# Graph network over an 8192 by 8192 adjacency: which sweep counts the non-zeros

### What is the reference?

```python
deg = jnp.maximum((adj != 0).astype(jnp.float32).sum(-1), 1.0) ** -0.5
h = relu(layernorm(x));  z = h
for k in range(2):
    z = tanh(concat([adj @ z, z], axis=1) @ W0[k])
x = x + z
h = relu(layernorm(x))
x = x + relu((h - deg[:, None] * (adj @ h)) @ W1 + b)
```

### What does the change do?

In the first sweep the count used to take the blocks on and below the diagonal (36 blocks), and in the second those above it (28). Now the first sweep counts every block of rows 1 to 7 and block (0, 0), 57 blocks, and the second only the 7 blocks of row 0 right of the diagonal, in its last step. All other counts in the second sweep go. The order of the loads, TensorE's program, the ring and the number of counted tiles stay.

```diff
     def is_counted(key):
         sweep, row, col = key
-        return col <= row if sweep == 0 else col > row
+        if row == 0:
+            return col == 0 if sweep == 0 else col > 0
+        return sweep == 0
...
-            count((1, LAST - 1, LAST))
             y_and_norm(LAST)
             norm_last(NB)
-            count((1, LAST - 2, LAST))
             take_counts(LAST)
             x2_sum(LAST - 1)
             y_and_norm(LAST - 1)
             norm_last(NB + 1)
             take_counts(LAST - 1)
             take_column(LAST, LAST)
-            count((1, LAST - 3, LAST))
-            count((1, LAST - 2, LAST - 1))
             for row in range(LAST - 2, 0, -1):
-                if row == LAST - 3:
-                    count((1, row, row + 2))
-                    count((1, row, row + 1))
-                elif row < LAST - 3:
-                    for col in range(LAST, row, -1):
-                        count((1, row, col))
                 x2_sum(row)
                 y_and_norm(row)
```

### What did one profiled run look like?

One profiled execution on the slowest core, in us unless ns is written; L12 is line 12 of the kernel. 1 busy time (PEld: TensorE's weight loads), 2 busy tenths in 40 slices (PEclk: granted clock), 3 DMA queues, 4 the chain that ended last, 5 costly groups with the idle time before them and its releaser, 6 DMA issues.

```text
span 1424.0 us, 12094 instructions
## 1 busy us (share of the span) xinstructions
PE 1402.0 (98%) x4944; PEld 554.7 (39%) x4944; DVE 756.4 (53%) x755; ACT 70.9 (5%) x118; POOL 37.6 (3%) x25
## 2 busy tenths in 40 slices
PE   6999999999999999999999999999999999999998
PEld 3433333433433343444433443434434443333333
DVE  5222533635915657829934663936826924644234
ACT  2200000000000000000001001000000000000000
POOL 2100000000000000000000000000000000000020
PEclk9999999999999999999999999999999999999999
DMA  9999999999979987957956999999999989999998
GB/s 367 420 421 421 421 422 421 422 419 423 421 294 415 396 369 306 421 217 324 383 210 253 421 400 372 388 346 423 356 366 422 397 323 423 421 422 420 400 422 339
DMA packets 77143, 542.07 MB, mean 381 GB/s; under 512 B 9376, under 2 KB 9632, under 8 KB 11552
## 3 DMA queue, kind: packets, MB, share of 16 engines
q1 hardware_dynamic: 76176, 541.10, 93.3%
q10 hardware_dynamic: 912, 0.20, 0.1%
HBM read 539.16 MB, written 2.10 MB: 380 GB/s over the span
## 4 chain that ended last, share of the span: by engine, by line
PE 93%; DMA 6%; DVE 0%; ACT 0%; issue 0%; POOL 0%; POOLq 0%
PE acc L217 60%; PE side L217 28%; DMA ring<-in_adj 6%; PE prod L275 2%; PE turned L269 1%; PE side L299 1%; PE acc L308 0%; PE acc L381 0%; DMA xres<-in_x 0%; PE prod L284 0%; PE side L308 0%; ACT cat L693 0%; POOL rstd L765 0%; DVE centred L498 0%; DVE pre L500 0%
## 5 line engine op out<-in xcount | busy, mean ns | idle before, releaser
L217 PE MATMUL acc<-ring,cat 128*128 128x512 f32 (+1 forms) x2752 | 914.2, 594 | 5.0 <-DMA ring<-in_adj 3.0
L524 DVE SCALAR_TENSOR_TENSOR tally<-ring,tally 128x1024 uint8<-128x1024 f32 x504 | 617.4, 1225 | 107.5 <-DMA ring<-in_adj 75.8
L217 PEld LDWEIGHTS acc<-ring,cat 128*128 128x128 f32 (+1 forms) x2752 | 362.5, 165 | 533.2 <-issue 520.5
L217 PE MATMUL side<-ring,cat 128*64 128x512 f32 (+1 forms) x1696 | 425.1, 595 | 1.1 <-DMA ring<-in_adj 1.1
L217 PEld LDWEIGHTS side<-ring,cat 128*64 128x64 f32 (+1 forms) x1696 | 143.4, 144 | 256.4 <-issue 252.6
L569 DVE TENSOR_TENSOR partial<-partial,side 128x512 f32<-128x512 f32 x34 | 23.4, 687 | 152.9 <-PE side L217 152.9
L521 DVE TENSOR_SCALAR tally<-ring 128x1024 uint8<-128x1024 f32 x8 | 5.6, 694 | 120.2 <-DMA ring<-in_adj 120.1
L765 POOL TENSOR_TENSOR rstd<-var,minus_half 128x8 f32<-128x8 f32 x16 | 26.2, 1638 | 1316.3 <-DVE var L504 1316.3
L547 DVE TENSOR_TENSOR pre<-acc,partial 64x512 f32<-64x512 f32 x14 | 9.7, 690 | 83.5 <-PE acc L217 83.3
L538 DVE TENSOR_TENSOR pre<-acc,partial 64x512 f32<-64x512 f32 x12 | 8.3, 688 | 79.5 <-PE acc L217 79.3
L721 ACT ACTIVATE act_t<-pre 128x512 f32<-128x512 f32 x8 | 5.0, 629 | 533.7 <-DVE pre L538 533.7
(11 more groups left out here) (62 smaller groups left out, 179.9 us busy)
## 6 DMA issues: line engine op xcount, KB each, us to landing
ring<-in_adj SPq DMA_DIRECT2D x512, 1024.0 KB, 13.1
xres<-in_x SPq DMA_DIRECT2D x8, 256.0 KB, 16.0
out<-xres SPq DMA_DIRECT2D x7, 256.0 KB, 17.5
out<-xres SPq DMA_DIRECT2D x2, 128.0 KB, 1.7
w<-in_w ACTq DMA_DIRECT2D x6, 16.0 KB, 8.8
w<-in_w ACTq DMA_DIRECT2D x2, 32.0 KB, 7.8
bias<-in_b ACTq DMA_DIRECT2D x1, 32.0 KB, 12.6
```

The lines of the kernel that those rows point to most:

```text
L217: return nc.tensor.matmul(out, weights, ring[:, n % RING, s, half * HALF:(half + 1) * HALF], start=start, stop=False, skip_group_check=True)
L524: nc.vector.scalar_tensor_tensor(out=tally[:, row], in0=tile_in, scalar=0.0, in1=tally[:, row], op0=ALU.not_equal, op1=ALU.add).then_inc(c ...
```

### How fast was the old version?

| | before |
|---|---|
| median of 3 runs | 1425.26 us (1425.13 to 1425.81) |
| time of the profiled execution | 1425.84 us |
| its span | 1424.0 us |
| PE busy | 1402.0 us (98%) |
| DVE busy | 756.4 us (53%) |
| counting, L524: 504 operations | 617.4 us, mean 1225 ns |
| counting, L521: 8 operations that open a row's count | 5.6 us, mean 694 ns |
| DMA | 542.07 MB, mean 381 GB/s |
| chain that ended last | PE 93%, DMA 6% |

### What happened to the run time?

About level: a run takes 0.16% more time than it did.

| | before | after |
|---|---|---|
| median | 1425.25 us (22 runs, 1424.34 to 1427.02) | 1427.45 us (22 runs, 1425.93 to 1430.15) |
| time of the profiled execution | 1425.84 us | 1428.61 us |
| its span | 1424.0 us | 1426.8 us |
| PE busy | 1402.0 us (98%) | 1403.6 us (98%) |
| DVE busy | 756.4 us (53%) | 756.6 us (53%) |

The ratio is 1.0016, with a 95% interval of 1.001 to 1.0022: 2.2 us slower, small but clear of noise. The work is the same to the operation; it stands elsewhere. The page's slices of VectorE after show where: full through the first sweep from row 1 on, nearly empty in the second up to its last step.

What follows compares the result with a forecast made beforehand. The prediction took TensorE to bound the kernel where the change acts. Its sum was 1425.3 + 0.5 (row 1) + 1.3 (row 4) - 0.5 (second sweep) = 1426.6 us, with a range of 1423.5 to 1431.5 us.

Steps and rivals of the forecast that it cites:

- TensorE bounds the kernel: From about 200 us to the last step, matmuls run back to back; TensorE busy 98.18 of 100 us around the sweeps' turn.
- the counts taken out of the second sweep give back at most 1.82 us: Second sweep: removing VectorE's counts there returns no more than TensorE's 1.82 us idle around the sweeps' turn; 0.5 us taken.
- A block costs VectorE 10.3 us: First sweep: counting without pause takes 1.29 us a tile, 10.3 us a block; five blocks with the sum about 53 us.
- row 4 is 2.5 us short: First sweep, row 4: VectorE needs about 53 us against TensorE's 50.7 us; a wait of about 1.3 us is left.
- Row 1 is 4 us short: First sweep, row 1: VectorE needs about 105 us against TensorE's 101.0 us; a wait of about 0.5 us is left.
- the room in front of the products: First sweep: `x1_sum` has 2 to 3 us before TensorE needs it, as two pairs of tiles go ahead of the products.
- Nothing behind the rows is idle: After the short rows 1 and 4: TensorE has no idle time to absorb waits, whole shortages being 4 and 2.5 us.
- The ring's lead: Load ring: its lead covers VectorE's later slot releases; no time was added for them.
- The strongest way to slower: Rows 1 and 4: other waits use up the room, TensorE waits 4 and 2.5 us; 1431.8 us; slower by over 0.2%: 0.30.

### Why was the prediction right in its mechanism and short in its sum?

The prediction said 1426.6 us, no change that counts; measured was 1427.45 us, 2.2 us slower (ratio 1.0016, interval 1.001 to 1.0022). The main cause: in row 1 and row 4 of the first sweep VectorE now counts longer than TensorE takes for the row, all counts of a row stand ahead of the sum (`x1_sum`) that lets the next row's small products go, and TensorE, which has no idle time behind it up to the last load, waits 1.74 and 1.23 us. With the counts of two blocks, one in each of these rows, put back into the second sweep the kernel took 1425.49 us against 1425.55 us before (ratio 1.0, interval 0.9991 to 1.0008).

- *TensorE bounds the kernel, and the counts taken out of the second sweep give back at most 1.82 us; 0.5 us was taken.* Right as a bound, but the 0.5 us did not come from there. Between 700 and 800 us TensorE was busy 98.18 us before and 98.17 us after, while VectorE went from 51.86 to 28.78 us, and the delay of 3.33 us behind row 4 was still 3.33 us at the start of the last column. With the 21 counts left out of the kernel before altogether it took 1425.8 us, ratio 1.0004 (0.9996 to 1.0013). A give-back of nearly this size, 0.56 us, came from another place, the wait for the last load; that the two numbers agree is luck.
- *A block costs VectorE 10.3 us, five blocks and a sum 53 us; row 4 is 2.5 us short, of which about 1.3 us is left as a wait.* Right: five blocks took 51.67 us, the wait was 1.23 us, and 1.22 to 1.57 us in the runs that moved other counts or sums.
- *Row 1 is 4 us short, and the room in front of the products leaves a wait of 0.5 us.* This is the step that failed, by its size: the wait was 1.74 us. VectorE's part of it was right: from the sum of row 0 to that of row 1 it took 103.3 us (96.39 to 199.69 us), which is the 105 us less three short opening operations, and the room, foretold as 2 to 3 us, was 2.1 us (from the start of the sum to the products 4.23 us at row 0, 2.12 us at row 1). What was wrong is TensorE's row, 101.0 us, taken from one trace as a fixed length. In row 1 that length is set by the loads. The chain of waits before, just ahead of the products of row 1, is a load and then the eight matmuls on it:

```profile
166.68 31.18 DMA ring<-in_adj
...
197.91 1.94 PE side L217 x8
```

  The 40 loads of the row land about 2.48 us apart, 99.4 us in all. In that trace they took 101.0 us, mostly because one landed 3.77 us after the load ahead of it. VectorE, which began on each of the two as it landed, shows it (timeline before):

```profile
184.18 2.48 DVE L524 SCALAR_TENSOR_TENSOR tally<-ring,tally 128x1024 uint8<-128x1024 f32 x2 [9.73 <-DMA ring<-in_adj]
187.95 7.67 DVE L524 SCALAR_TENSOR_TENSOR tally<-ring,tally 128x1024 uint8<-128x1024 f32 x6 [1.29 <-DMA ring<-in_adj]
```

  The table has the start of the products behind row 0 and behind row 1 in the traces of all eight kernels, and, under "loads", the time between the landings of the two loads whose matmuls stand just ahead of these products (block back: the count of one block of that row stands in the second sweep again; sum moved: that row's sum stands ahead of the row's last count):

| kernel | behind row 0, us | behind row 1, us | between | loads | wait for VectorE's sum |
|---|---|---|---|---|---|
| before | 98.80 | 199.78 | 100.98 | 100.98 | none |
| row 1's block back | 100.16 | 199.50 | 99.34 | 99.34 | none |
| both blocks back | 99.72 | 199.29 | 99.57 | 99.56 | none |
| second sweep's counts left out | 101.20 | 200.59 | 99.39 | 99.39 | none |
| row 1's sum moved | 100.95 | 200.31 | 99.36 | 99.36 | none |
| after | 100.62 | 201.81 | 101.19 | 99.38 | 1.74 |
| row 4's block back | 101.67 | 202.86 | 101.19 | 99.36 | 1.76 |
| row 4's sum moved | 100.04 | 201.00 | 100.96 | 99.40 | 1.50 |

  Where TensorE does not wait for the sum, the products are as far apart as the loads; with every block counted ahead of the sum VectorE makes it 101.0 to 101.2 us. Without a late load in the row the loads take 99.4 us, and 101.2 - 99.4 = 1.8 us is the term that should have stood for 0.5 us. By the trace before alone it would have been 0.2 us. With 1.8 us for row 1, 1.3 us for row 4 and 0.6 us back at the last load the sum is 1425.3 + 1.8 + 1.3 - 0.6 = 1427.8 us, against 1427.45 us measured.
- *Nothing behind the rows is idle, so a wait goes to the end whole.* Nearly: TensorE waited 0.60 us for the last load before and not at all after. The trace after was 3.33 us behind the trace before at the products of row 4 and at the start of the last column, and 2.77 us behind it past the last load; one execution's loads are in these figures, and the medians differ by 2.2 us.
- *The ring's lead covers the later releases.* Right. The load queue's waits for VectorE rose from 29.9 to 71.5 us, but TensorE's waits for loads fell from 4.7 to 2.6 us; with the two blocks back the load queue's were still 50.7 us, at no cost that shows.
- *The strongest way to slower, 1431.8 us (just outside the stated range, which ended at 1431.5): TensorE waits out the whole shortage.* It did not come, but what it rests on is real. With the sum of row 1 put ahead of the last count of its row, VectorE stood idle for TensorE, the count it owed fell into the next row, TensorE waited 7.08 us there, and the kernel took 1436.84 us.

The Trainium skill, "PSUM — Partial Sum Buffer", section "Engine vs sequencer instructions", states that VectorE's queue is strictly first in, first out. The trace agrees: after the change the 1.41 us sum of row 4 began at 470.74 us, behind the counts, although TensorE had gone on to the next row's matmuls 2.7 us earlier, at 468.04 us.

The Trainium skill, "VectorE: DVE Perf Modes", section "The TRN2 errata — SBUF-src ops pay a fixed extra latency per instruction", gives (N + 151) / 0.96 ns for an add of two float32 tensors; for N = 1024 that is an estimate of 1224 ns. The count's operation, of one float32 and one byte operand, measured 1225 ns.

### What carries over to other kernels?

An engine that is busy half the time over the whole span can still be the one that is late in a stretch: compare, stage by stage, what it must do ahead of each hand-over with what the bounding engine does meanwhile, and look at what stands ahead of the hand-over in program order. Work moved off a stretch where nobody waits for it gives nothing; work moved into a stretch where its engine has no time over costs its excess, and putting the hand-over earlier in the order only moves the debt to the next one unless there is time over to pay it in. Where the margin is a few microseconds, look at what sets the length of a stage: if the chain of waits shows loads there, take the length from the pace of the loads or from several traces, for one late load can make it longer in one execution.

### What was not expected of the hardware?

A wait of TensorE of 1.74 us left its granted clock at 1.00 (products of 0.64 us right behind it). A wait of 7.08 us, with TensorE idle from 306.7 to 313.7 us, was followed by the lower level: the same products took 1.11 us, and the granted clock, 1.00 from 307 to 311 us, was 0.50 of 2.4 GHz, which is 1.2 GHz, from 312 to 318 us, and 1.00 again from 319 us on (stretches of the kernel with row 1's sum moved: us, busy PE, PEld, DVE, ACT, POOL, clock, DMA share, GB/s).

```profile
307.00:311.00 4.00, 0.00 (x0) 0.00 (x0) 3.47 (x4) 0.00 (x0) 0.00 (x0) 1.00 1.02 424
312.00:318.00 6.00, 4.26 (x14) 2.37 (x16) 5.76 (x6) 0.88 (x2) 0.00 (x0) 0.50 0.81 335
319.00:325.00 6.00, 6.00 (x30) 1.96 (x28) 5.69 (x6) 0.00 (x0) 0.00 (x0) 1.00 0.09 31
```

It cost 2.3 us on top of the wait. The Trainium skill, "TensorE: Matmul & The Clock Gate", Part 1, names these two levels and says that idleness brings the lower one; the trace agrees, with these numbers.

The loads ran at 418 to 422 GB/s from 20 to 200 us in the traces before and after, and yet the products behind row 0 started within a range of 2.9 us over the eight traces (98.80 to 101.67 us). Single late loads are part of it: in the trace before the one late load fell into row 1, and in the trace after one of row 0's loads landed 3.96 us after the load ahead of it. What makes a load late stays open.
